# Linear attention: the fourth sequence's masked spreading on ScalarE instead of VectorE

## The edit

VectorE spreads only three of the four sequences of a group. ScalarE makes the fourth copy at the end of its slot, by eight activations of 128x128 elements, one for each run `a`: each reads the attention values in the order e, h, scales them by the column `own_run[:, a]`, and writes every eighth element of the buffer. A new semaphore `fourth_ready` tells TensorE when the second part is complete, and tells VectorE when the attention values of two groups ago have been read.

```diff
+            def spread_fourth(g):
+                n = 2 * g + 1
+                act.wait_ge(att_ready, g + 1)
+                if n >= 4:
+                    act.wait_ge(dense_ready, n - 3)
+                src = att[g % 2][:, 3, :].rearrange("p (h e) -> p e h", e=DEPTH0)
+                dst = spread[n % 4][:, 1, :, :].rearrange("p e (h a) -> p e h a", h=HEADS0)
+                for a in range(P // RUN):
+                    last = act.activation(dst[:, :, :, a], src, ACT.Copy, scale=own_run[:, a:a + 1])
+                last.then_inc(fourth_ready, 1)
...
             act.wait_ge(loaded["L0_xattn"], 16 * n_loads["L0_xattn"])
+            act.wait_ge(consts_ready, 1)
...
                     last.then_inc(x_ready, 1)
+                if live(g):
+                    spread_fourth(g)
...
             def dense(g, part):
                 pe.wait_ge(spread_ready, 2 * g + part + 1)
+                if part:
+                    pe.wait_ge(fourth_ready, g + 1)
...
                 seq.done(dve.reciprocal(z[g % 2][:], z[g % 2][:]))
                 seq.wait()
+                if g >= 2:
+                    dve.wait_ge(fourth_ready, g - 1)
...
-                    for s in range(2):
+                    for s in range(2 - part):
                         src = att[g % 2][:, 2 * part + s, :].rearrange("p (h e) -> p e h", e=DEPTH0)
```

More of the change, by code:

```diff
@@ L389, in linear_attention @@
         kv_ready, kvs_ready, num_ready, att_ready = m.sem("kv_ready"), m.sem("kvs_ready"), m.sem("num_ready"), m.sem("att_ready")
-        spread_ready, dense_ready, biased_ready = m.sem("spread_ready"), m.sem("dense_ready"), m.sem("biased_ready")
+        spread_ready, fourth_ready, dense_ready, biased_ready = m.sem("spread_ready"), m.sem("fourth_ready"), m.sem("dense_ready"), m.sem("biased_ready")
         out_var, out_shift, out_normed, res_ready = m.sem("out_var"), m.sem("out_shift"), m.sem("out_normed"), m.sem("res_ready")
```

## What the kernel has to compute

```python
q_prime = jax.nn.relu(qh) + EPS_K
k_prime = (jax.nn.relu(kh) + EPS_K) * em
vh = vh * em
kv = jnp.einsum('bhnd,bhne->bhde', k_prime, vh)
z = 1.0 / (jnp.einsum('bhnd,bhd->bhn', q_prime, k_prime.sum(axis=-2)) + EPS_K)
att = jnp.einsum('bhnd,bhde,bhn->bhne', q_prime, kv, z)
att = att.reshape(bsz, -1, D_MODEL)      # heads and tokens are not transposed back first
out = att @ dense_w + dense_b
return _layernorm(out, ln_gamma, ln_beta)
...
x = _layernorm(x + _L0_xattn_ref(x, ctx_1024, ...), axis=-1)
```

## Baseline

| what | value |
| --- | --- |
| median of 3 runs | 1575.07 us (1568.33 to 1575.85) |
| the profiled execution | 1569.51 us, its span 1567.8 us |
| busy over the span | PE 1220.5, PEld 987.0, DVE 913.1, ACT 818.9, POOL 686.0 us |
| busy from 200 to 345 us, in the linear attention | PE 104.59, PEld 103.10, DVE 114.20, ACT 75.79, POOL 84.89 us |
| granted TensorE clock, 220 to 240 and 240 to 260 us | 1.00 and 0.84 of full speed |
| 32 spreadings (L670), shortest, median, longest | 1210, 2166, 2295 ns |

### One profiled run, no edit

One profiled execution on the slowest core, in us unless ns is written; L12 is line 12 of the kernel. 1 busy time (PEld: TensorE's weight loads), 2 busy tenths in 40 slices (PEclk: granted clock), 3 DMA queues, 4 the chain that ended last, 5 costly groups with the idle time before them and its releaser, 6 DMA issues. The chain is left out here.

```text
span 1567.8 us, 23358 instructions
## 1 busy us (share of the span) xinstructions
PE 1220.5 (78%) x7786; PEld 987.0 (63%) x7787; DVE 913.1 (58%) x1993; ACT 818.9 (52%) x1634; POOL 686.0 (44%) x615
## 2 busy tenths in 40 slices
PE   3444587746099607888689999999999799999997
PEld 1222587746066406666568778877877778788885
DVE  2666388743033262788345666666667467778665
ACT  4554566331022204777456666666666465555554
POOL 0000368432500160011436556655756447776765
PEclk9666699775599856999679999999999689999999
DMA  8500000001211113000000000000000043343341
GB/s 163 164 0 0 0 2 1 1 27 51 64 45 43 32 44 87 1 1 1 1 1 1 2 1 1 1 1 1 2 1 2 0 118 123 117 134 126 128 125 61
DMA packets 70538, 65.57 MB, mean 42 GB/s; under 512 B 16760, under 2 KB 49442, under 8 KB 70306
## 3 DMA queue, kind: packets, MB, share of 16 engines
q1 hardware_dynamic: 61090, 57.02, 12.7%
q0 software_dynamic: 2048, 4.20, 0.9%
q10 hardware_dynamic: 7296, 3.02, 0.8%
HBM read 54.38 MB, written 9.83 MB: 41 GB/s over the span
## 5 line engine op out<-in xcount | busy, mean ns | idle before, releaser
L2017 POOL TENSOR_TENSOR t_hidden_part<-t_hidden,t_hidden_part 128x512 fp32r<-128x512 f32 x136 | 175.8, 1294 | 92.7 <-ACT t_hidden_part L2067 91.8
L2087 ACT ACTIVATE t_act_gate<-t_bank 128x512 f32<-128x512 f32 x136 | 81.1, 596 | 99.5 <-PE t_bank L2137 99.1
L2324 DVE TENSOR_TENSOR t_bank<-t_act_gate,t_bank 128x512 f32<-128x512 f32 x128 | 88.8, 694 | 65.4 <-PE t_bank L2137 34.9
L2137 PE MATMUL t_bank<-t_xT_high,t_wT_high 128*128 128x512 f32 x272 | 108.5, 399 | 0.5
L2137 PE MATMUL t_bank<-t_xT_low,t_wT_high 128*128 128x512 f32 x272 | 106.8, 393 | 0.0
L2137 PE MATMUL t_bank<-t_xT_high,t_wT_low 128*128 128x512 f32 x272 | 106.3, 391 | 0.0
L2331 DVE TENSOR_TENSOR t_hidden<-t_bank,t_combine 128x512 f32<-128x512 f32 x128 | 88.3, 690 | 4.1
L590 PE MATMUL la_bank<-L_xattn_dense_w,la_spread 128*128 128x128 f32 x512 | 70.6, 305 | 24.8 <-DVE la_res L693 24.8
L2067 ACT ACTIVATE t_hidden_part<-t_hidden 128x512 fp32r<-128x512 f32 x136 | 85.1, 626 | 7.9 <-DVE t_hidden L2331 7.4
L1512 POOL TENSOR_TENSOR L_xattn_Wkv<-L_xattn_Wkv,sa_top 128x960 f32<-128x960 f32 x32 | 57.4, 1792 | 67.8 <-DVE sa_top L1781 67.8
L2137 PE MATMUL t_bank<-t_hidden_part,t_wT_high 128*128 128x512 f32 x272 | 86.2, 398 | 0.3 <-POOL t_hidden_part L2017 0.3
(11 more groups left out here) (398 smaller groups left out, 3472.5 us busy)
## 6 DMA issues: line engine op xcount, KB each, us to landing
t_combine<-weights_of SPq DMA_DIRECT2D x256, 128.0 KB, 2.9
sorted_x<-t_zeros SPq DMA_DIRECT2D x1, 2496.0 KB, 10.3
X<-in_x SPq DMA_DIRECT2D x4, 512.0 KB, 8.0
L_ffn_fc<-in_L_ffn_expert_fc SPq DMA_DIRECT2D x1, 2048.0 KB
L_ffn_proj<-in_L_ffn_expert_proj SPq DMA_DIRECT2D x1, 2048.0 KB
out<-X SPq DMA_DIRECT2D x8, 256.0 KB, 3.0
ctx<-in_ctx SPq DMA_DIRECT2D x1, 1920.0 KB, 16.7
t_x_in<-sorted_x SPq DMA_DIRECT2D x3, 448.0 KB, 3.7
```

Source lines behind the costliest of these rows:

```text
L2017: pool.tensor_tensor(parts[1][u % (LAG1 + 1)][:], hidden[u % 4][:], parts[0][u % (LAG1 + 1)][:], ALU.subtract).then_inc(hidden_ready, 1)
L2087: act.activation(act_gate[u % 2][:], gate_bank[u % 2][:], ACT.Silu).then_inc(act_ready, 1)
L2137: done = pe.matmul(dst[:], weights[k], moving[l], start=(first and n == 0), stop=(last and n == 2))
L2324: dve.tensor_tensor(dst[:], act_gate[u % 2][:], up_bank[u % 2][:], ALU.mult).then_inc(product_ready, 1)
```

## On the chip

The edit saved 1.0% of the run time.

The changed kernel takes 1555.01 us (median of 4 runs, 1554.11 to 1556.03) against 1572.46 us for the kernel before (1568.33 to 1575.85, 4 runs). The ratio is 0.9897, with a 95% interval of 0.9871 to 0.9923: some 16 us (12 to 20) less. The two medians are 17.5 us apart.

The account below looks back on a forecast made before the run. The prediction took the VectorE-TensorE ring in the linear attention to bound the kernel: 14.7 us of spreadings less 2.5 us for ScalarE gave about 12 us gained, so 1563 us, range 1555 to 1571 us.

Parts of the forecast that it names:

- The ring of bias addition, first dense half, numerators, attention values and spreadings: Linear attention: VectorE and TensorE set the pace together, 18.02 us between bias additions, of which four spreadings take 7.86 us.
- Eight spreadings fewer are 14.7 us: VectorE in the linear attention: 32 spreadings cost 57.0 us, 1.84 us each; eight fewer take 14.7 us off the ring.
- The fourth copy has time enough, the added waits find their counts reached: Copy needed only by the next round's second dense half, so latency is covered; added TensorE and VectorE waits cost nothing.
- Eight copies cost ScalarE up to 3.4 us: ScalarE, per group: four similar activations took 1.69 us, so eight of 128x128 should take up to 3.4 us.
- The feared double price: ScalarE's strided copies cost near 7 us a group, overfilling idle time; kernel near 1589 us; slower by over 0.5%: chance 0.08.
- ScalarE's idle time is overfilled in the full rounds, which costs 2.5 us: ScalarE's 4.63 us idle less 3.4 us lets full rounds shrink only about 1.2 us, not 2; some 2.5 us off.
- A shorter idle may keep TensorE's clock up; that is not in the sum: TensorE in the linear attention: shorter idle before dense halves may keep its clock up; given no size in the sum.

## Afterwards

### Why the prediction had the direction and the path right, and the gain too small

The main cause of the measured outcome: VectorE and TensorE work in a ring in the linear attention, and one spreading came off it in each of eight groups. VectorE's spreadings of a group got 1.1 to 2.3 us shorter in seven groups and 0.2 us longer in the last. With that spreading put back on VectorE, and ScalarE's copies kept, the kernel took 1569.85 us beside 1570.13 us for the kernel before, and the block 147.5 us, as before (147.1 us). The second cause is TensorE's clock: with the shorter wait of TensorE it stayed up in four more of the first dense halves, the half of TensorE's products of a group that waits for the bias addition. In the kernel before, with only TensorE's idle time filled by products that nobody reads, the block fell by 6.7 us, from 147.1 to 140.4 us, and the kernel took 1561.67 us beside 1568.02 us. (The block is the stretch of the linear attention from its first spreading to the next block's first instruction on GpSimd.)

How the 14.7 us that the block lost split between the two is known only roughly. With the idle time filled in fitting amounts in both kernels, the block of the changed one is 10.15 us shorter; the filling gained 6.73 us in the kernel before and only 2.16 us in the changed one, which leaves 4.6 us to the clock. With two to three times as many filling products it is 13.69 us shorter, which leaves 1.0 us. Both pairs are disturbed: in the first one dense half of the changed kernel was slow (2.8 us) and the spreadings of the kernel before had become 3.6 us longer, in the second the filling held dense halves back in both kernels. So the removal itself is some 10 to 14 us, and the clock some 1 to 5 us.

Point by point:

- *The ring of bias addition, first dense half, numerators, attention values and spreadings sets the pace, and a spreading comes off it.* Right. The round that took 18.02 us took 14.48 us.
- *Eight spreadings fewer are 14.7 us.* Too much. They fell from 57.0 to 44.9 us, 12.1 us, as the 24 that are left take 1.92 us on the mean instead of 1.84 (and since neighbouring records overlap a little, a quarter of the busy 57.0 us is only 14.25 us); the last three took 4.83 us, more than four before (4.63 us), as one of GpSimd's instructions on the residual now ran beside them. The first round gained 0.07 us though its spreadings were 2.3 us shorter. There TensorE was busy for 13.78 of 13.89 us before and for 13.71 of 13.82 us after, and so TensorE's own work set that round.
- *The fourth copy has time enough, the added waits find their counts reached.* Right. TensorE's second dense half follows the numerators without idle time in every round.
- *Eight copies cost ScalarE up to 3.4 us.* Nearly right: 3.46 to 3.54 us for the eight of a group, although each reads and writes with a step of eight elements. The feared double price did not come.
- *ScalarE's idle time is overfilled in the full rounds, which costs 2.5 us.* Wrong; it cost nothing. The step counted two of ScalarE's waits in one round, 4.63 us, and took what was left over it as lost. ScalarE's busy time in the full round before was 12.23 of 18.03 us, which leaves 5.8 us. Even that does not bound the round: from the copies of 240.46 to those of 256.50 ScalarE took 16.04 us, while the ring went round in 14.7 us. But the copies are only due a slot later. They started 0.1 us after the first spreading of their group at 226.41, 0.5, 1.8 and 1.9 us after it in the next three groups, and together with it again at 286.10. So ScalarE ran late and caught up. With the copies left out from group 2 on, the rounds from group 3 to 4 (14.72 us) and from 6 to 7 (11.19 us) were the same, and no round got shorter by it.
- *A shorter idle may keep TensorE's clock up; that is not in the sum.* This term was named, and counted as zero without a reason. The dense products fell by 5.2 us (70.6 to 65.4), four first halves by 1.3 to 1.6 us each, while the last two halves together rose from 9.01 to 10.32 us. The signs of it stood in the trace before: a half after 1.69 us of idle took 3.81 us, one after 2.35 us took 5.44 us, and the change was to take about 2 us from the idle times of 2.35 to 4.06 us ahead of four halves.

So the sum was 14.7 - 2.5 + 0 = 12 us. The spreadings fell by 12.1 us, so the first two terms came near it by luck: one was 2.6 us too large, and the other took off 2.5 us for a cost that was not there. What was missing is the clock, and the block gave 14.7 us. The measured 1555.01 us is 8 us below the forecast of 1563 us and lies at the very bound of the range of 1555 to 1571 us; that it is inside is luck too. The ratio of 0.9897 is 16 us, with 12 us at the edge of its interval; what lies beyond the block's 14.7 us is within what the rest of the program varies by from run to run.

The Trainium skill's page "SBUF — State Buffer", section "Who interferes with whom", says that a VectorE instruction with two SBUF inputs contends with a GpSimd instruction that reads SBUF, and that "PE and ACT never wait on anyone." The trace agrees: a spreading, whose two inputs both lie in SBUF, took 1.2 us alone and up to 2.3 us beside GpSimd, while ScalarE's eight copies took 3.5 us with GpSimd busy (226.47 us) and 3.46 us with it idle (286.10 us).

### What to carry to other kernels

Where two engines work in a ring, work moved to a third engine is worth what it takes off the ring. Here the third engine's work was free, as its result was due a round later and its lateness, up to 1.9 us, was made up in a later round; so sum its idle time over several rounds, not over one. Before summing, look at how long TensorE idles in the ring and at what clock its next products run: if the change shortens that idle time, its products may get shorter as well, as four halves did here, and this is a term of its own, to be given a size and a chance. To weigh that term, fill TensorE's idle time with products that nobody reads, and check that the filling ends before the releaser does: about twice the products that fitted gained 1.9 us of the block instead of 6.7.

### What the runs showed of the hardware that was not expected

The dense half is 32 records and takes 3.8 us at the upper clock, and 5.1 to 6.8 us when it begins at the lower one, which the idle time ahead of it sets only roughly. In the kernels before and after, 1.49, 1.69, 1.78 and 2.14 us kept the clock, and 2.35, 2.63, 3.22 and 4.06 us did not. But with ScalarE's copies left out 2.82 us kept it and 2.13 us did not. What decides between them these runs do not show. A gain in one round can lose the clock in another. In the changed kernel with TensorE's idle time filled in three rounds, one faster round made the next spreadings meet GpSimd's work, which doubled the next idle time (1.49 to 3.17 us) and cost 2.8 us more in the half behind it; with ScalarE's copies left out two halves took 5.44 and 6.71 us instead of 3.81 and 6.14, and the block was 1.5 us longer with less work in it.

A filling of TensorE also changes VectorE's spreadings. They took 57.0 us without it and, in these groups by line, 190 to 320 us, of the kernel before with fitting filling, 60.6 us:

```profile
L687 DVE TENSOR_TENSOR la_spread<-la_att,la_own_run 128x1024 f32<-128x1024 f32 x32 | 60.6, 1953 | 0.3
```

The dense products fell by about 10 us (70.6 to 60.1), and 3.6 us of that was given back here, most of it where the last two groups' spreadings met GpSimd's work (6.29 and 5.95 us for four, 4.63 us before). Here a shorter ring brought instructions of the two engines together that had passed each other.
